# A cross-attention and feed-forward block: v0 in two transfers, Silu's table load and three splits placed elsewhere

### Which function is being tuned?

```python
x = layernorm(x_in)
h = rmsnorm(x, w_ln)
q, k, v = h @ w_q.T, ctx @ w_k.T, ctx @ w_v.T          # 4096 columns each, 32 heads
score = q_h @ k_h.T + position_bias                    # per head, masked
attn = softmax(score) @ v_h
x = x_in + (x + attn @ w_out.T)
z = layernorm(x)
h = silu((z @ Wg.T) * ag) * ((z @ Wu.T) * au)
out = x + (h @ Wd.T) * ad
```

### Which lines change?

The weights of v0 come as two arrays, each of 128 x 1024 and contiguous in HBM, with a semaphore of its own for the first; the product of v0 waits for the first half before chunk 0 and for the second before chunk 2. ScalarE's dummy activation that loads Silu's table stands behind the whole attention loop and no longer behind the exponentials of group 7. ScalarE has one more gap for splits, between the probabilities' copy and the values' copies of group 7, which takes one piece from the gap before v7's copy. On VectorE one piece moves from behind the normalised probabilities of group 7 to behind its copy of pt. (By the lists of ScalarE: one gap 4 to 3, new gap 1; by those of VectorE: 1 to 0, and 1 to 2.)

```diff
+HALVED = ("v", 0)
...
 HI_FILL = [0, 0, 0, 1, 3, 1, 1, 2, 0, 0, 2, 2, 0, 0, 2, 0, 2, 1, 1, 0, 2, 2, 1, 0, 1, 2, 1, 3, 0, 2, 0, 0, 4, 0, 0,
-           0, 1, 1, 2, 1, 3, 0, 0, 3, 0, 0, 3, 0, 2, 0, 2, 0, 4, 0, 2, 4, 4, 0, 4, 0, 4, 0]
-LO_FILL = [0, 0, 0, 2, 2, 2, 4, 2, 0, 4, 2, 5, 1, 2, 4, 0, 1, 3, 4, 0, 4, 3, 1, 4, 2, 2, 1, 1, 1, 2, 3, 1, 3, 2, 0,
+           0, 1, 1, 2, 1, 3, 0, 0, 3, 0, 0, 3, 0, 2, 0, 2, 0, 3, 0, 1, 2, 4, 4, 0, 4, 0, 4, 0]
+LO_FILL = [0, 0, 0, 2, 2, 2, 4, 2, 0, 4, 2, 5, 1, 2, 4, 0, 1, 3, 4, 0, 4, 3, 1, 4, 2, 2, 0, 1, 2, 2, 3, 1, 3, 2, 0,
            2, 1, 1, 3, 1]
...
+                if item == HALVED:
+                    sp.dma_start(raw[i % RAW][:, 0:width // 2], v0[0]).then_inc(half_in, 16)
+                    sp.dma_start(raw[i % RAW][:, width // 2:width], v0[1]).then_inc(w_in[i % RAW], 16)
+                    return
...
                     elif what == "values":
                         if g == G - 1:
                             take_probs(g)
+                            fill()
                         take_values(g)
                         fill()
...
                     elif what == "scores":
                         exponentials(g)
-                        if g == G - 1:
-                            act.activation(warm[:, :], minus_half[:, :], ACT.Silu).then_inc(act_warm, 1)
                         fill()
...
+            act.activation(warm[:, :], minus_half[:, :], ACT.Silu).then_inc(act_warm, 1)
             for c in range(DC):
                 act.wait_ge(x_turned, c + 2)
...
                         if c == 0:
+                            pe.wait_ge(half_in, 16)
+                        if c == DC // 2:
                             pe.wait_ge(w_in[INDEX[item] % RAW], loaded(INDEX[item]))
...
+        "v0": by_group(a("L0_xattn_w_v"))[0].reshape(P, 2, DC * GW // 2).transpose(1, 0, 2),
...
-        "wv": by_group(a("L0_xattn_w_v")),
+        "wv": by_group(a("L0_xattn_w_v"))[1:],
```

More of the change, by code:

```diff
@@ L119, with program @@
 HI_FILL = [0, 0, 0, 1, 3, 1, 1, 2, 0, 0, 2, 2, 0, 0, 2, 0, 2, 1, 1, 0, 2, 2, 1, 0, 1, 2, 1, 3, 0, 2, 0, 0, 4, 0, 0,
-           0, 1, 1, 2, 1, 3, 0, 0, 3, 0, 0, 3, 0, 2, 0, 2, 0, 4, 0, 2, 4, 4, 0, 4, 0, 4, 0]
-LO_FILL = [0, 0, 0, 2, 2, 2, 4, 2, 0, 4, 2, 5, 1, 2, 4, 0, 1, 3, 4, 0, 4, 3, 1, 4, 2, 2, 1, 1, 1, 2, 3, 1, 3, 2, 0,
+           0, 1, 1, 2, 1, 3, 0, 0, 3, 0, 0, 3, 0, 2, 0, 2, 0, 3, 0, 1, 2, 4, 4, 0, 4, 0, 4, 0]
+LO_FILL = [0, 0, 0, 2, 2, 2, 4, 2, 0, 4, 2, 5, 1, 2, 4, 0, 1, 3, 4, 0, 4, 3, 1, 4, 2, 2, 0, 1, 2, 2, 3, 1, 3, 2, 0,
            2, 1, 1, 3, 1]
-def program(nc, begin, begin_x, bias, pairs, wq, wk, wv, wo, wgu, wgu_last, wd, wd_last, wd_end, ag, ad, out):
+def program(nc, begin, begin_x, bias, pairs, v0, wq, wk, wv, wo, wgu, wgu_last, wd, wd_last, wd_end, ag, ad, out):
     f32 = mybir.dt.float32
@@ L207, in program @@
         begin_in = [sem(f"begin_in{n}") for n in range(DC)]
+        half_in = sem("half_in")
         w_in = [sem(f"w_in{i}") for i in range(RAW)]
@@ L281, in source @@
                     return wd[n] if n < len(FB) - 1 else wd_last
-                return wo[n] if kind == "o" else {"q": wq, "k": wk, "v": wv}[kind][n - PAIR * (kind == "k")]
+                return wo[n] if kind == "o" else {"q": wq, "k": wk, "v": wv}[kind][n - PAIR * (kind == "k") - (kind == "v")]
             def load(i):
```

### Where does the old version spend its time?

The page is one execution under the profiler, slowest core; times in us unless marked ns, Lnnn a source line. Parts: engine busy times, 40 slices in busy tenths (PEclk is TensorE's granted clock), DMA queues, the critical chain, the costliest instruction groups (busy, mean ns, idle before and its releaser), DMA issues.

```text
span 156.7 us, 2266 instructions; the slowest of 8 cores (154.9 to 156.7 us)
## 1 busy us (share of the span) xinstructions
PE 149.7 (96%) x809; PEld 126.3 (81%) x809; DVE 125.0 (80%) x154; ACT 118.1 (75%) x214; POOL 19.0 (12%) x24
## 2 busy tenths in 40 slices
PE   6699999999999999999999999999999799999993
PEld 6599578678888888888888888898888578889872
DVE  0003506996997999999789998999996999999992
ACT  3100225999999999999699999899989849948720
POOL 1005005003300040040302300002000005000000
PEclk9999999999999999999999999999999999999999
DMA  4999999999999999999999999999999999995001
GB/s 96 285 307 314 320 330 367 341 319 343 338 335 365 329 339 341 323 351 340 337 318 315 316 324 347 323 349 341 324 346 298 297 330 321 322 209 180 0 0 67
DMA packets 8041, 46.01 MB, mean 294 GB/s; under 512 B 896, under 2 KB 1152, under 8 KB 3424
## 3 DMA queue, kind: packets, MB, share of 16 engines
q1 hardware_dynamic: 8032, 45.89, 89.9%
HBM read 45.62 MB, written 0.26 MB: 293 GB/s over the span
## 4 chain that ended last, share of the span: by engine, by line
PE 65%; DVE 16%; DMA 9%; ACT 5%; issue 2%; SPq 2%; ACTq 0%
PE bank L723 47%; DVE w_lo L533 10%; DMA raw<-in_wv 9%; PE bank L904 3%; PE bank L894 3%; PE bank L926 3%; PE bank L818 2%; PE bank L788 2%; ACT w_hi L378 2%; PE bank L855 2%; SPq L305 2%; PE bank L913 2%; DVE negmax L553 1%; DVE sc L551 1%; DVE at_lo L572 1%
## 5 line engine op out<-in xcount | busy, mean ns | idle before, releaser
L533 DVE TENSOR_TENSOR w_lo<-raw,w_hi 128x1024 fp32r<-128x1024 f32 (+1 forms) x52 | 62.7, 1241 | 8.5 <-ACT w_hi L378 8.1
L378 ACT ACTIVATE w_hi<-raw 128x1024 fp32r<-128x1024 f32 (+1 forms) x52 | 51.1, 1033 | 3.6 <-DMA raw<-in_wv 2.0
L343 POOL TENSOR_TENSOR bias<-bias,maskadd 128x512 f32<-128x512 f32 x8 | 13.7, 1715 | 77.6 <-DMA bias<-in_bias 77.6
L723 PE MATMUL bank<-w_hi,cT_hi 128*128 128x512 f32 x56 | 22.9, 408 | 0.0
L723 PE MATMUL bank<-w_hi,cT_lo 128*128 128x512 f32 x56 | 21.9, 391 | 0.0
L723 PE MATMUL bank<-w_hi,xT_hi 128*128 128x512 f32 (+1 forms) x52 | 20.5, 394 | 0.0
L533 DVE TENSOR_TENSOR w_lo<-first,w_hi 128x1024 fp32r<-128x1024 f32 x16 | 19.0, 1218 | 1.4 <-ACT w_hi L378 1.3
L723 PE MATMUL bank<-w_hi,xT_lo 128*128 128x512 f32 (+1 forms) x52 | 19.3, 380 | 0.0
L378 ACT ACTIVATE w_hi<-first 128x1024 fp32r<-128x1024 f32 x16 | 16.2, 1058 | 0.1
L723 PE MATMUL bank<-w_lo,cT_hi 128*128 128x512 f32 x56 | 15.2, 390 | 0.0
L723 PE MATMUL bank<-w_hi,at_hi 128*128 128x512 f32 x36 | 14.6, 405 | 0.0
(11 more groups left out here) (96 smaller groups left out, 234.6 us busy)
## 6 DMA issues: line engine op xcount, KB each, us to landing
raw<-in_wq SPq DMA_DIRECT2D x7, 1024.0 KB, 23.2
raw<-in_wo SPq DMA_DIRECT2D x7, 1024.0 KB, 22.2
raw<-in_wv SPq DMA_DIRECT2D x6, 1024.0 KB, 20.2
raw<-in_wk SPq DMA_DIRECT2D x4, 1024.0 KB, 22.4
bias<-in_bias SPq DMA_DIRECT2D x8, 256.0 KB, 22.4
first<-in_wv SPq DMA_DIRECT2D x2, 1024.0 KB, 21.5
first<-in_wk SPq DMA_DIRECT2D x2, 1024.0 KB, 22.4
first<-in_wgu SPq DMA_DIRECT2D x2, 1024.0 KB, 19.9
```

The lines of the kernel that those rows point to most:

```text
L343: pool.tensor_tensor(bm[g % BIAS][:, :, :], bm[g % BIAS][:, :, :], maskadd[:, :, :].broadcast_to([P, HG, S]), ALU.add).then_inc(bm_ready, 1)
L378: act.activation(part_of(w_hi, item, piece), part_of(raw, item, piece), ACT.Copy, scale=scale)\
L533: dve.tensor_tensor(part_of(w_lo, item, piece), part_of(raw, item, piece), part_of(w_hi, item, piece), ALU.subtract).then_inc(lo_ready, 1)
L723: return pe.matmul(dst, stationary[part][0:rows, c, :], chunk_of(ring, item, c, cols), start=first, stop=last)
```

### What were the times without the change?

| | before |
|---|---|
| median of 2 runs, us | 168.19 (159.38 and 177.0) |
| profiled execution, time, us | 158.45 |
| its span, slowest core, us | 156.7 (cores 154.9 to 156.7) |
| granted TensorE clock | 1.0 (0.998 on one core) |
| busy: PE / DVE / ACT / POOL | 96% / 80% / 75% / 12% |
| DMA | 46.01 MB, mean 294 GB/s |
| chain that ended last | PE 65%, DVE 16%, DMA 9%, ACT 5% |

### What did the forecast say?

TensorE, nearly dense from 16.8 us, was taken to bound the kernel. Gains of 0.14 us (start) and 1.2 (last group), less 0.1 (VectorE), sum to 1.2 us: 157.7 us, range 156.5 to 159.6, within 2% at 0.92.

### Did it help?

New time over old: 0.9942, so faster.

The changed kernel takes 157.94 us (median), the kernel before beside it 159.2 us. The ratio is 0.9942, with a 95% interval of 0.9921 to 0.9962: 0.6 to 1.3 us less, within 2%.

A forecast was written before the change was run, and what follows sets the result against it.

The forecast's parts named there:

- the 0.14 us forecast for the start: At the start, v0's first half comes sooner, but transposes hold TensorE until 16.67 us; only 0.14 us up to 16.81 won.
- the 0.1 us that VectorE was to give back: Near the last group, VectorE has the same five splits up to the residual sum and may give back 0.1 us.
- The main cause: Near the last group, Silu's load (1.28 us, dummy 0.20) precedes at_hi; TensorE loses some 1.0 us, plus 0.24 for at_lo.
- The gain at the last group: Without the load, at_hi starts near 117.2, at_lo near 118.5, pt near 121, before TensorE wants it at 122.2; 1.2 us won.
- The load's new place: After ScalarE's last splits, near 126 us, two microseconds ahead of the norm's copies; costs nothing.
- The feared way to a slower kernel: VectorE's splits overrun at_lo 7, the load reaches the norm: 1.5 us back; second transfer delays the queue; 159.9 us.
- Who ends the wait: Before values 7, VectorE's pt, coming only at 123.03 us, was taken as what TensorE waits for; values start at 123.54.
- v0 in halves: At the start, v0's product waits for a transfer landing at 16.68 us; transposes begin at 16.07, run 0.60; 0.14 us won.

### Why was the prediction right, and where its steps were off?

The forecast was a gain of 1.2 us, to 157.7 us; measured were 157.94 us and a ratio of 0.9942 (0.9921 to 0.9962), 0.9 us less. The outcome was forecast rightly, the table load as the cause too, and one of the two sources of the gain did not exist. That the sum came so close owes something to luck: the 0.14 us forecast for the start did not come, and the 0.1 us that VectorE was to give back was not lost either.

**The main cause.** Silu's table load of 1.28 us, and 0.20 us for its dummy, stood between the exponentials of the last group and everything that this group's values need. ScalarE's timeline in the kernel before, around the load:

```profile
116.99 0.19 ACT L414 ACTIVATION_READ_ACCUMULATOR nrm<-sc,negmax 128x1 f32 x1
...
118.49 0.20 ACT L478 ACTIVATE warm<-minus_half 128x1 f32<-128x1 f32 x1
118.60 0.58 ACT L432 ACTIVATE at_hi<-bank 128x512 fp32r<-128x512 f32 x1
```

In the kernel after, the last read of the exponentials' sums stands at 117.09 us, and the copy at_hi starts at 117.18 and not at 118.60. Behind the whole attention loop the load costs nothing. The distance on TensorE from the turned probabilities of group 7 to the transposes of the norm fell from 8.37 to 7.22 us (means of 8 cores). With the load alone moved it fell to 7.29 and the kernel had a ratio of 0.9916 (0.9884 to 0.9948); with v0 left whole and load and splits moved the distance was 7.23 us and the ratio 0.9893 (0.9867 to 0.9918). The Trainium skill, page "ScalarE: Activation LUTs", section "What ACT_TABLE_LOAD costs", gives 1283 ns for the load and about 1380 ns for a drain beside it, 2.66 us for a switch. The trace agrees with the load, 1.28 us; the drain isn't seen here: the last exponential's accumulator read ended at 117.18 us, the load started at 117.19, and the next copy at 118.60, 1.42 us for the whole.

**The gain at the last group, forecast as 1.2 us less 0.1 that VectorE gives back.** It measured 1.15 us. The chain ran as forecast: at_hi started at 117.18 us (117.2 forecast), at_lo at 118.65 (118.5) and pt at 121.43 (near 121). The step with VectorE was over-careful: its two splits behind pt put off at_lo of the last group (the part of its attention result that VectorE makes) by under 0.1 us, and TensorE's distance from the values of group 7 to the norm's transposes even fell from 5.46 to 5.39 us. With the splits moved and the load left in place, though, it rose to 5.65.

**The load's new place.** Forecast near 126 us, free. It started at 126.23 on the slowest core, and on all eight cores ScalarE still waited 0.87 or 0.88 us for TensorE ahead of the norm's copies. The feared way to a slower kernel, the load reaching into the norm, didn't come.

**Who ends the wait.** The prediction followed the profile, which named VectorE's copy of pt, at 123.03 + 0.42 = 123.45 us. ScalarE's copy of v7 ended at 122.86 + 0.58 = 123.44 us in the same profile, and the values need both:

```profile
122.86 0.58 ACT L391 ACTIVATE v<-bank 128x512 f32<-128x512 f32 x1
```

With only the three splits moved, pt ended at 122.90 us and the values started at 123.78, behind the copy of v7 that ended at 123.68. The splits alone therefore won only 0.64 us at the values and 0.45 at the norm's transposes (ratio 0.9967, 0.9944 to 0.9990), and with the load gone they add 0.07 us. The load was early on both ways, so the sum came out all the same.

**v0 in halves: the step that failed.** The prediction gave it 0.14 us, off in two ways. Locally it was far too small: it read the 0.60 us that the transposes' span lasts as the time that TensorE is held, while v0's product follows them by 0.44 us wherever it need not wait, and it took one core, where 0.30 us were to be had, for eight, where it was 1.31 - 0.44 = 0.87 us on average. And then it assumed that what is won at the start carries through a dense TensorE. It doesn't: behind v0 come q0, v1, the bias and q1, and their weights land when the stream brings them. In the kernel before (means of 8 cores) q0's weights landed at 19.58 us and its product started at 20.04; v1's landed at 22.65, ScalarE's split of them took 1.06 us, and the copy of the turned q0 behind that split, which the first scores need, started at 23.86. So however early v0 comes, at most 0.46 us could be won at q0's product and about 0.2 us at that copy. The prediction took its wait from the slowest core, where the profile's chain passes v0's transfer; it does so on two of the eight cores only, while on five it passes v1's and on one q1's. On the slowest core of the changed kernel the chain goes through v1's transfer, which landed at 23.72 us, and the first scores waited 1.29 us. With only v0 halved the kernel was not faster but up to 0.4% slower (1.0022, 1.0005 to 1.0040). With the wait of the first scores taken away, by putting v1's split behind the copy that they need, the kernel with halves started v0's product 0.49 us sooner than the one with v0 whole (16.49 against 16.98 us), but q0's product behind it at the same time (20.44 against 20.50), as its weights landed at 20.20 us and 19.89, and the turned probabilities of group 0 too (32.81 against 32.88). The Trainium skill, page "DMA: Bandwidth & Descriptors", section "Queues, rings and completion order", says that each of the 16 engines consumes descriptors in ring order. By that rule halving one transfer brings its first half sooner and nothing behind it, and the trace agrees: in the changed kernel the first half landed at 14.89 us, the second at 16.30 (all of v0 at 16.35 before), and v1's weights landed 9.64 to 9.68 us behind the last transfer ahead of v0 in three profiles with halves, and 9.53 to 9.81 us behind it in five with v0 whole (means of 8 cores each).

**What stays open.** Why the halves cost anything at all. All three comparisons point the same way, 1.0022 against 1, 0.9942 against 0.9893, and 0.9919 against 0.9899. The first interval leaves out 1; the second two don't overlap, but were measured apart, beside a kernel before that took 158.6 us in the one and 159.8 in the other; the third two overlap. Behind the transfer ahead of v0 the stream shows no delay, but that transfer itself landed later with halves in each comparison, 13.26 us against 12.95, 13.61 against 13.30 to 13.39, and 13.77 against 13.49, and x was turned 15.71, 15.73 and 16.05 us after the start against 15.17, 15.43 to 15.69, and 15.61. The cores of one execution scatter by 0.5 to 1 us (standard deviation), so this may be chance, and no run isolated it. With only v0 halved TensorE also waited 0.2 us for VectorE's at_lo on 7 of 8 cores ahead of the last group's values, which came 3.16 us behind the turned probabilities and not 2.91; this wait is gone in the changed kernel. Whether another order of VectorE's splits at the start would let some of v0's gain through was not tried. The gain by the timed ratio of the kernel with only load and splits moved, 1.3 to 2.1 us, is also more than the 1.14 us that its trace shows.

### What carries over to other kernels?

A table load belongs where its engine waits anyway, not right behind the last use of the old table: there it stood ahead of work that two engines and then TensorE waited for, and moving it was worth 1.1 us for a load of 1.28. A transfer that TensorE waits for is worth splitting only if the next ones in the queue aren't waited for as well; look three or four transfers ahead, on all cores, before counting the first wait as a gain. The chain of the slowest core may pass a transfer that is on the chain of few others, here on two of eight. Where two copies end within 0.01 us of each other ahead of a wait, the profile names one, and a change must shorten both: here the copy that it did not name held back 0.44 us of what the splits alone could have won at the values (2.27 us against 1.83).

### What did the runs show of the hardware?

The wait for the first weights differs from core to core: in one execution of the kernel before, v0's product started between 15.71 and 17.12 us, and its wait behind the transposes of x was 0.30 us on one core and 1.61 us on another, all at a granted clock of 0.998 to 1.0, which is the 2.4 GHz level. A profile's slowest core showed the smallest of the eight waits. And two transfers of 128 rows of 4 KB brought the same bytes no later than one of 128 rows of 8 KB: counted from the landing of the transfer ahead, 2.92 to 3.04 us against 3.21 to 3.40 (by the clock, 16.30 to 16.69 us against 16.35 to 16.84), and the weights of v1 behind them 9.64 to 9.68 us against 9.53 to 9.81.
